# Neighbour averages as two float32r products of split rows

**Profiler page.** The page is one execution under the profiler, slowest core; times in us unless marked ns, Lnnn a source line. Parts: engine busy times, 40 slices in busy tenths (PEclk is TensorE's granted clock), DMA queues, the critical chain, the costliest instruction groups (busy, mean ns, idle before and its releaser), DMA issues. The chain is left out here.

```text
span 4098.0 us, 47338 instructions
## 1 busy us (share of the span) xinstructions
PE 3118.7 (76%) x13799; PEld 2350.2 (57%) x13800; DVE 2064.2 (50%) x5095; ACT 772.4 (19%) x1562; POOL 1143.2 (28%) x1204
## 2 busy tenths in 40 slices
PE   3899979979989645999939954667667676776596
PEld 2577768868877533888825533545445454553384
DVE  7999923323334450000056634666666666665144
ACT  0122212222222331233303310000000000003131
POOL 3700000000000024000040034666666666620304
PEclk8999989989999756999969975777767677776798
DMA  2722255534420014122133223344344443413123
GB/s 77 286 96 96 96 135 129 129 104 130 130 82 0 1 50 130 59 69 77 56 78 127 116 90 98 108 112 120 106 113 119 113 123 113 123 36 100 59 84 98
DMA packets 321692, 406.51 MB, mean 99 GB/s; under 512 B 42535, under 2 KB 261521, under 8 KB 318129
## 3 DMA queue, kind: packets, MB, share of 16 engines
q1 hardware_dynamic: 249536, 227.87, 17.8%
q0 software_dynamic: 55792, 159.24, 13.8%
q10 hardware_dynamic: 16256, 18.10, 1.4%
HBM read 282.57 MB, written 122.54 MB: 99 GB/s over the span
## 5 line engine op out<-in xcount | busy, mean ns | idle before, releaser
L496 PE MATMUL counts_acc<-onehot_lo,onehot_key 128*128 128x400 bf16 x2000 | 363.9, 338 | 48.8 <-DVE onehot_key L478 48.7
L2470 POOL DMA_INDIRECT relations_or_ring<-relation_rows,table_row x280 | 278.7, 995 | 426.9 <-SPq L2244 258.2
L475 DVE TENSOR_SCALAR onehot_lo<-node_ids,source_lo 128x800 bf16<-128x800 int16 x1000 | 357.9, 432 | 0.0
L496 PEld LDWEIGHTS counts_acc<-onehot_lo,onehot_key 128*128 128x128 bf16 x2000 | 268.4, 139 | 148.3 <-DVE onehot_key L478 88.1
L2610 PE MATMUL att_po<-att_near,att_onehotT 128*128 128x64 f32 x1568 | 242.4, 307 | 90.3 <-issue 83.2
L607 PE MATMUL agg_agg<-xn_or_ring,agg_slab 128*128 128x257 f32 x1250 | 278.8, 382 | 26.2 <-DMA agg_slab<-edge_counts 26.2
L607 PE MATMUL agg_agg<-x_gnn,agg_slab 128*128 128x257 f32 x1250 | 277.2, 381 | 19.5 <-DMA agg_slab<-edge_counts 19.5
L2470 POOL DMA_INDIRECT tables_or_ring<-relation_rows,table_row x252 | 249.0, 988 | 148.2 <-issue 72.9
L2470 POOL DMA_INDIRECT xn_or_ring<-relation_rows,table_row x252 | 251.1, 996 | 133.8 <-issue 71.7
L2610 PEld LDWEIGHTS att_po<-att_near,att_onehotT 128*128 128x128 f32 x1568 | 225.4, 222 | 99.8 <-issue 98.8
L607 PEld LDWEIGHTS agg_agg<-xn_or_ring,agg_slab 128*128 128x128 f32 x1250 | 238.7, 191 | 62.1 <-DMA agg_slab<-edge_counts 26.2
(11 more groups left out here) (507 smaller groups left out, 5127.4 us busy)
## 6 DMA issues: line engine op xcount, KB each, us to landing
agg_slab<-edge_counts SPq DMA_DIRECT2D x50, 1600.0 KB, 8.0
edge_counts<-counts_out SPq DMA_DIRECT2D x100, 400.0 KB, 2.3
relation_rows<-tables_or_ring SPq DMA_DIRECT2D x25, 1056.0 KB, 3.9
att_targets<-targets SPq DMA_DIRECT2D x28, 896.0 KB
wide_w<-L_ffn_W ACTq DMA_DIRECT2D x14, 1024.0 KB, 7.1
expert_rows_in<-blank_rows POOLq DMA_DIRECT2D x34, 256.0 KB
expert_rows_out<-blank_rows POOLq DMA_DIRECT2D x33, 256.0 KB
ffn_xin<-expert_rows_in SPq DMA_DIRECT2D x31, 256.0 KB
```

Source lines behind the costliest of these rows:

```text
L475: nc.vector.tensor_scalar(oh_lo[:, k, j, :], c.nodes[:, 0:LO], lo[:, ds(at + j, 1)], None, ALU.is_equal)
L496: mm = nc.tensor.matmul(acc[:, k, h, 0:HALF_LO], oh_key[:, k, :, j], oh_lo[:, k, j, h * HALF_LO:(h + 1) * HALF_LO], start=False, stop=Fals ...
L2470: self.nc.gpsimd.indirect_dma_start(self.slots[p % RING][:, j, :], None, self.rows_of, bass.IndirectOffsetOnAxis(ap=self.c.row[:, n:n + 1] ...
```

**Old kernel.**

| | before |
|---|---|
| time, median of 3 | 3807.23 us (3806.04 to 3809.34) |
| span of the profiled execution | 4098.0 us |
| TensorE matmul busy in it | 3118.7 us (76%) |
| VectorE busy | 2064.2 us (50%) |
| ScalarE busy | 772.4 us (19%) |
| GpSimd busy | 1143.2 us (28%) |
| DMA | 406.51 MB, mean 99 GB/s |

**Computes.**

```python
def _gnn_layer(x, row, col, W, b, g, beta):
    n = x.shape[0]
    neigh = x[col]
    agg = jax.ops.segment_sum(neigh, row, num_segments=n)
    deg = jax.ops.segment_sum(jnp.ones((row.shape[0],), x.dtype), row, num_segments=n)
    deg = jnp.maximum(deg, 1.0)[:, None]
    h = (x + agg / deg) @ W.T + b
    mu = jnp.mean(h, axis=-1, keepdims=True)
    var = jnp.mean(jnp.square(h - mu), axis=-1, keepdims=True)
    hn = (h - mu) * jax.lax.rsqrt(var + EPS) * g + beta
    return jax.nn.silu(hn)
row, col = (edge_index[0], edge_index[1])
x = _gnn_layer(x, row, col, W0, b0, g0, beta0)
x = _gnn_layer(x, row, col, W1, b1, g1, beta1)
...
xn = _layernorm(x, axis=-1)
x = x + _L0_gnn_ref(xn, edge_index, ...) + _L0_mix_ref(xn[None], ...)[0]
```

**Modification.** The rows are split into a high part, rounded to float32r, and a low part, the difference. Each block of the slab is multiplied with both, in float32r, into the same PSUM sum. The counts are stored twice, rounded to float32r and whole. For up to 32 targets with an in-degree of at least 4097 a new stage, `heavy_targets`, fetches the whole counts of their rows as sources, stores what the rounding left as a table of 64 rows, and one more product per tile adds them, with the chosen rows picked at the start of each `aggregate`. The new stage also loads the weights. The slabs now lie over `x_residual` and over the normalised rows, and the second layer loads the input rows again. The rows are normalised tile by tile within the counting. (`XW` is 258, `SEL` is 32, `HEAVY` is 4097.)

```diff
 # count_edges, GpSimd
+                for t in range(NT):
+                    if t:
+                        pl.wait_ge(turned, t + 1)
+                        pl.wait_ge(low, t)
+                    nc.gpsimd.tensor_scalar(rows_n, c.x[:, t, :], c.row_mean[:, t:t + 1],
+                                            c.row_rstd[:, t:t + 1], ALU.subtract, ALU.mult).then_inc(normed, 1)
+                    clear(t)
+                    pl.wait_ge(high, t + 1)
+                    nc.gpsimd.tensor_tensor(c.lo0[:, t, :], rows_n, c.hi0[:, t, 0:D].bitcast(F32), ALU.subtract
+                                            ).then_inc(low, 1)
...
 # count_edges, ScalarE and SyncE, one window
+                    nc.scalar.copy(rounded[:, k, :, :], acc[:, k, :, 0:HALF_LO])
+                    nc.scalar.copy(per_key[:, ds(w, 1)], acc[:, k, 1, HALF_LO:HALF_LO + 1])
                     nc.scalar.copy(out[:, k, :, :], acc[:, k, :, 0:HALF_LO]).then_inc(evac, 1)
...
-                    sp.dma_start(counts[ds(w * CW, CW), :].rearrange("d (h n) -> (d h) n", n=LO),
-                                 out[:, k, :, :].rearrange("p a n -> p (a n)")).then_inc(stored[k], 16)
+                    for rows, kept_as in ((counts, rounded.bitcast(F32)), (whole, out)):
+                        sp.dma_start(rows[ds(w * CW, CW), :].rearrange("d (h n) -> (d h) n", n=LO),
+                                     kept_as[:, k, :, :].rearrange("p a n -> p (a n)")).then_inc(stored[k], 16)
...
+def heavy_targets(g, c, per_key, whole, rest, sel, ones_of, weights):
...
+                nc.gpsimd.indirect_dma_start(rows, None, whole, bass.IndirectOffsetOnAxis(ap=index[:, 0:1], axis=0)
+                                             ).then_inc(rows_in, 16)
...
+                sp.wait_ge(low_s, 1)
+                for k in range(2):
+                    sp.dma_start(rest[k * SEL:(k + 1) * SEL, :], rows).then_inc(stored, 16)
...
+                act.wait_ge(rows_in, 16)
+                nc.scalar.copy(high, rows).then_inc(high_s, 1)
...
+                for i in range(4):
+                    mm = nc.tensor.matmul(pin[:, 0:NT], fold[:, (3 - i) * CW:(7 - i) * CW], per_key[:, i::4],
+                                          start=i == 0, stop=i == 3)
...
+                for b in range(NT):
+                    mm = nc.tensor.matmul(pid[0:SEL, 0:1], sel[:, b, 0, :].bitcast(F32), ids[:, b:b + 1],
+                                          start=b == 0, stop=b == NT - 1)
...
+                nc.vector.tensor_tensor(rows, rows, high.bitcast(F32), ALU.subtract).then_inc(low_s, 1)
...
 # aggregate, SyncE and TensorE, one tile
+                    sp.dma_start(slab_rest[:, b, :].bitcast(F32), rest[:, ds(t * P, P)]).then_inc(loads[b], 16)
...
                     for k in range(NT):
-                        mm = nc.tensor.matmul(pa[:, b, 0:D + 1], slab[:, b, k * P:(k + 1) * P],
-                                              xn[:, k, 0:D + 1], start=(k == 0), stop=(k == NT - 1))
-                    mm.then_inc(agg, 1)
+                        nc.tensor.matmul(pa[:, b, 0:XW], slab[:, b, k * P:(k + 1) * P], hi[:, k, :],
+                                         start=(k == 0), stop=False)
+                        nc.tensor.matmul(pa[:, b, 0:D], slab[:, b, k * P:(k + 1) * P], lo[:, k, :],
+                                         start=False, stop=False)
+                    nc.tensor.matmul(pa[:, b, 0:XW], slab_rest[:, b, :], chosen, start=False, stop=True).then_inc(agg, 1)
...
 # aggregate, TensorE, at the start
+                for n, rows in enumerate((hi, lo)):
+                    for b in range(NT):
+                        mm = nc.tensor.matmul(pc[0:2 * SEL, n, 0:rows.shape[2]], sel[:, b, :, :].rearrange("p a k -> p (a k)"),
+                                              rows[:, b, :], start=b == 0, stop=b == NT - 1)
...
 # aggregate, VectorE, one tile
-                        in1=tile_of(xn, t), op0=ALU.mult, op1=ALU.add).then_inc(staged, 1)
+                        in1=tile_of(hi, t).bitcast(F32), op0=ALU.mult, op1=ALU.add))
+                    nc.vector.tensor_tensor(st[:, b, :], st[:, b, :], tile_of(lo, t).bitcast(F32), ALU.add
+                                            ).then_inc(staged, 1)
...
 # aggregate, ScalarE: at the start of the second layer, and after silu in the first
+                    act.dma_start(add_to[:, 0:NT - 1, :], x[0:(NT - 1) * P, :].rearrange("(t p) d -> p t d", p=P)
+                                  ).then_inc(rows_in, 16)
...
-                        nc.scalar.activation(tile_of(dst, t), h[:, b, :], ACT.Silu).then_inc(out_s, 1)
+                        act.wait_ge(low, t + 1)
+                        nc.scalar.activation(z[:, b, :], h[:, b, :], ACT.Silu).then_inc(out_s, 1)
+                        act.wait_ge(out_s, t + 3)
+                        nc.scalar.copy(tile_of(dst[0], t), z[:, b, :]).then_inc(high, 1)
...
 # aggregate, GpSimd, in the first layer
+                        nc.gpsimd.tensor_tensor(tile_of(dst[1], t), z[:, b, :], tile_of(dst[0], t).bitcast(F32),
+                                                ALU.subtract).then_inc(low, 1)
```

More of the change, by code:

```diff
@@ L21 @@
 I16 = mybir.dt.int16
+F32R = mybir.dt.float32r
 ALU = mybir.AluOpType
@@ L65 @@
 HALF_LO = LO // 2
+XW = D + 2
+SEL = 32
+HEAVY = 4097
 assert GRP * ROWS == NC and NPART * PART == NC and PH <= P
@@ L151, in sb, with over @@
     def sb(self, ctx, name, shape, dt=F32):
+        self.at[name] = -(-self.nc.sbuf_base // 32) * 32
         return ctx.enter_context(self.nc.sbuf_tensor(name, shape, dt))[(slice(None),) * len(shape)]
+    def over(self, other, name, shape, dt=F32):
+        return self.nc.alloc_sbuf_tensor_at(name, shape, dt, offset=self.at[other])[(slice(None),) * len(shape)]
     def ps(self, ctx, name, shape, dt=F32):
@@ L541, in stage @@
                     act.wait_ge(normed, t + 1)
-                    act.wait_ge(turned, t + 1)
-                    nc.scalar.copy(rows_st, tile_of(c.xn, t)).then_inc(staged, 1)
+                    nc.scalar.copy(tile_of(c.hi0, t), rows_n).then_inc(high, 1)
                 def keep(t):
@@ L562, in _ @@
                 tiles(sp, NCW, window)
                 for s in stored:
-                    sp.wait_ge(s, 16 * (NCW // 2) + 16)
-def aggregate(g, name, c, counts, xn, wt, bias, gain, shift, dst=None, add_to=None, bounds=None, following=()):
+                    sp.wait_ge(s, 32 * (NCW // 2) + 32)
+def heavy_targets(g, c, per_key, whole, rest, sel, ones_of, weights):
     nc = g.nc
     with ExitStack() as ctx:
-        slab = g.sb(ctx, f"{name}_slab", [P, 2, NT * P])
+        fold = g.sb(ctx, "heavy_fold", [P, 7 * CW])
+        tri = g.sb(ctx, "heavy_tri", [P, P])
+        ones = g.sb(ctx, "heavy_ones", [P, P])
+        flag, ids = (g.sb(ctx, f"heavy_{n}", [P, NT]) for n in ("flag", "ids"))
+        few = g.sb(ctx, "heavy_few", [P, 4, NT])
+        index = g.sb(ctx, "heavy_index", [SEL, 1], I32)
+        rows = g.sb(ctx, "heavy_rows", [SEL, NP])
+        high = g.sb(ctx, "heavy_rounded", [SEL, NP], F32R)
+        pin = g.ps(ctx, "heavy_in", [P, MMN])
+        prank = g.ps(ctx, "heavy_rank", [P, MMN])
+        pid = g.ps(ctx, "heavy_id", [P, MMN])
+        (const_in, ones_s, link_s, in_s, flag_s, rank_s, sel_s, id_s, index_s, rows_in, high_s, low_s, stored, w_in,
+         fill_s) = (
+            g.sem(f"heavy_{n}") for n in ("constants_in", "ones", "chain", "in_degrees", "flagged", "ranked", "selected",
+                                          "ids_out", "index", "rows_in", "rounded", "rest_ready", "rest_stored",
+                                          "weights_in", "filled"))
+        with nc.Block() as block:
+            @block.gpsimd
+            def _(pl):
+                nc.gpsimd.memset(ones, 1.0).then_inc(ones_s, 1)
+                nc.gpsimd.memset(ones_of.bitcast(F32), 1.0).then_inc(fill_s, 1)
+                pl.wait_ge(index_s, 1)
+                nc.gpsimd.indirect_dma_start(rows, None, whole, bass.IndirectOffsetOnAxis(ap=index[:, 0:1], axis=0)
+                                             ).then_inc(rows_in, 16)
+                pl.wait_ge(rows_in, 16)
+                pl.wait_ge(fill_s, 1)
+            @block.sync
+            def _(sp):
+                sp.dma_start(fold, g.io["c_fold"]).then_inc(const_in, 16)
+                sp.dma_start(tri, g.io["c_tri"]).then_inc(const_in, 16)
+                for dst, src in weights[0::2]:
+                    sp.dma_start(dst, src).then_inc(w_in, 16)
+                sp.wait_ge(low_s, 1)
+                for k in range(2):
+                    sp.dma_start(rest[k * SEL:(k + 1) * SEL, :], rows).then_inc(stored, 16)
+                sp.wait_ge(stored, 32)
+                sp.wait_ge(w_in, 16 * len(weights))
+            @block.scalar
+            def _(act):
+                for dst, src in weights[1::2]:
+                    act.dma_start(dst, src).then_inc(w_in, 16)
+                act.wait_ge(rows_in, 16)
+                nc.scalar.copy(high, rows).then_inc(high_s, 1)
```

(81 more changed lines are left out.)

78 lines of the change are left out of this document (48 added, 30 removed).

**Predicted.** The prediction took TensorE to bound the two neighbour-average layers, and the slab load to set 8.3 us per tile after the change. Tiles at -222 us plus 35 us of added work gave -187 us: 3620 us, range 3580 to 3690.

**Effect.** The kernel now needs 4.5% less time.

The kernel takes 3638.23 us after the change (3637.11 to 3640.56, 4 runs) against 3806.89 us before (4 runs): a ratio of 0.9554, 95% interval 0.9541 to 0.9568, 168.7 us less. The forecast was 3620 us, with a range of 3580 to 3690 us.

A forecast was written before the change was run, and what follows sets the result against it.

The forecast's parts named there:

- the load of the next slab: Neighbour-average layers: a 1600 KB slab at about 200 GB/s takes 8.0 to 8.3 us, setting 8.3 us per tile.
- the other loop that the prediction found close: Neighbour-average layers: ScalarE's loop per tile takes 7.5 us, plus another copy of 0.4 us in the first layer.
- The failed step: Layer products: a float32r matmul is one pass at twice an fp32 record's columns per time; product about 5.5 us.
- 222 us foreseen: Both layers of 25 tiles: each tile falls from 12.75 to 8.3 us, -222 us in all.
- The rival that was named: Layer products: float32r takes as long as an fp32 pass, tile stays 12.75 us, kernel 3842 us; chance of slower 0.06.
- the second copy of each window on ScalarE and the doubled stores: Counting: paced by VectorE, with ScalarE busy for 97 us, so two more copies and doubled stores hide: +3 us.
- the serial chain between counting and the first product: Stage before the first product: in-degrees, rank, ids, gather, rounding, subtraction and store add about +18 us.
- the picking of the chosen rows: Start of the layers' products: picking hides mostly behind the first slab, +2 us.
- The reload of 3.2 MB of rows: Second layer's start: rows load again beside its first slabs, +12 us at the slab's rate.
- -222 + 35 = -187 us: Whole kernel: -222 us from the tiles, +35 us from chain 18, reload 12, counting 3 and picking 2.

The follow-up runs named there:

- first trace of the kernel before: The original profile trace of the kernel before the change, unedited: 4098 us long, 291 us longer than its timed runs.
- second trace of the kernel before: The kernel before the change, run again with no edit: one time of 3803.36 us, and a trace of 3801.7 us.

**Why the prediction was right, and where a step failed.**

**The main cause.** The kernel is 168.7 us faster because the neighbour sums, on which TensorE was the limit, now take two float32r matmuls per block, 0.12 us apart, where the fp32 product took two passes 0.217 us apart. A tile of 128 targets went from 12.75 to 8.28 us, and the two layers of 25 tiles give back 225 us. With one fp32 product per block put back, and all else of the change kept, a tile took 13.2 us and the kernel 3885.55 us, 76 us above the kernel before. So the product carries the gain, and the rest of the change, taken together, is cost.

**The tile's time: the size was right, the limit was not.** The prediction had 8.3 us per tile, set by the load of the next slab, with TensorE needing only 7.4 us. The tile is 8.28 us, but TensorE itself sets it: with 13 of 25 blocks loaded, a slab landed in 4.9 instead of 7.6 us and the tile stayed at 8.2 to 8.3 us, and ScalarE, the other loop that the prediction found close, waits 1.5 to 1.6 us per tile for TensorE. The failed step was to price a float32r matmul at half of an fp32 record's spacing, 0.108 us, and the extra product as one more of them. Matmuls start 0.12 us apart, 50 of them in 6 us, the products of a tile span 6.22 us, and 0.31 us more pass between the start of the rest product and the turn; with 1.75 us for turn and projection (in which TensorE waits 0.5 us for ScalarE's copy) that is the whole tile. TensorE's time was put too low and the slab was made the limit, and the two errors met at the same number by luck: 222 us foreseen, 225 measured. The Trainium skill, "TensorE: Matmul & The Clock Gate", section "Wait — 56ns, not 53.3ns?", has back-to-back matmuls start N / 2.4 GHz plus about 2.5 ns apart at the full clock. By that figure 257 columns would take about 110 ns, an estimate; the float32r matmuls here, each with a weight load of its own, start about 119 ns apart, and the measurement decides. What makes the difference was not tried.

**The rival that was named**, that a float32r matmul takes as long as an fp32 pass, is out: 0.12 against 0.217 us.

**Counting: the step that failed.** The prediction let the second copy of each window on ScalarE and the doubled stores hide, for 3 us, because ScalarE was busy for only 97 of 442 us. Counting ends 27.5 us later (540.2 against 512.7 us for the last one-hot product; 21.6 us by the longer first trace of the kernel before). ScalarE's busy share was the wrong thing to look at: VectorE paces the counting, and over the counting VectorE's busy time rose from 437.0 to 452.4 us and its idle time by about 12 us.
- The second copy, taken out first, gave back 12.8 us. With both stores made from one copy, the kernel took 3625.76 us, the counting ended 12.8 us earlier, and VectorE's idle time before its windows fell from 20.6 to 9.5 us. How a copy on ScalarE delays VectorE is not shown. VectorE waited for TensorE only once before a window, for 1.1 us. It reads three registers from a table at the start of each window, but their times don't follow its idle time: without the second copy the median of the second load fell from 861 to 552 ns while that of the first rose from 764 to 880 ns, and before the change the second load took 312 ns beside as much idle time (9.1 us).
- The second store, taken out next, gave back 10.9 us: the kernel took 3614.33 us. VectorE's idle time before windows fell from 9.5 to 4.6 us and its busy time from 451.0 to 445.0 us. The one-hots' busy time fell by 12.2 us (367.4 to 355.2 us), but the first instruction of a window now took 331 instead of 232 ns, 9.9 us in all, and GpSimd's subtraction 3.8 instead of 0.8 us. So with one store GpSimd waits for longer, and VectorE loses less beside it. The Trainium skill, "SBUF — State Buffer", section "Who interferes with whom", says that VectorE and GpSimd share a pair of ports and that "Issue order, not op shape, decides who blocks"; these rows fit that. Why a second store turns that order was not tried.
- These two prices are steps of one order, with GpSimd's subtraction in place, and the 3.8 us that they leave of the 27.5 us are no price of that subtraction. With both copies and both stores kept, the subtraction left out and all rows normalised first, VectorE's busy time in the counting fell from 452.4 to 439.5 us, close to the 437.0 us before the change. So most of VectorE's added busy time goes with GpSimd's arithmetic beside it. The kernel still got slower (3650.25 us), as VectorE's idle time before windows rose from 20.6 to 35.6 us; ScalarE made one more small copy per tile there, so what the subtraction costs in the kernel's time stays open.

**The new stage and the reload: right in kind.** The prediction put the serial chain between counting and the first product at 18 us and the picking of the chosen rows at 2 us, mostly hidden behind the first slab; together they cost 19.4 us. The timeline after the change shows the chain: in-degrees, gather, rounding, subtraction, store, the first slab's load, and TensorE's wait for the picked rows.

```profile
549.33 1.90 PE L648 MATMUL heavy_in<-key_counts,heavy_fold 128*128 128x25 f32 x8 [8.78 <-DMA heavy_tri<-c_tri]
...
559.44 0.97 POOL L620 DMA_INDIRECT heavy_rows<-edge_counts_whole,heavy_index  x1 [12.90 <-DVE heavy_index L683]
563.77 2.86 ACT L642 CAST heavy_rounded<-heavy_rows 32x3200 fp32r<-32x3200 f32 x1 [21.55 <-DMA heavy_rows<-edge_counts_whole,heavy_index]
566.66 3.48 DVE L685 TENSOR_TENSOR heavy_rows<-heavy_rows,heavy_rounded 32x3200 f32<-32x3200 f32 x1 [7.51 <-ACT heavy_rounded L642]
570.17 0.82 SPq L633 DMA_DIRECT2D edge_counts_rest<-heavy_rows  x2
576.24 0.44 SPq L719 DMA_DIRECT2D slab<-edge_counts  x1
...
585.65 0.36 PE L734 MATMUL agg_agg<-xn_high,slab 128*128 128x258 f32 x1 [1.50 <-DVE agg_chosen L774]
```

The picking did not hide: the first product waited 1.50 us for the picked rows (last line), and with half of each slab loaded it came no earlier.

The reload of 3.2 MB of rows beside the second layer's first slabs was put at 12 us and cost 8.9 us (at the 200 GB/s that the prediction had for the slab, 3.2 MB alone would be 16 us). From the issue of that layer's first slab load to its first product 20.3 us passed (806.89 to 827.17), against 11.7 us before (873.25 to 884.95). TensorE's idle time just before that product is no further price: it was 11.9 us, and 19.0 us before the change. The layer's first products ran at a granted clock of 0.50 in both kernels (828 to 832 us here, 885 to 889 us in the second trace of the kernel before).

**The sum.** Foreseen: -222 + 35 = -187 us. Measured up to the mixing: -225 + 56 = -169 us, and -168.7 us in the timed runs. That these two agree so closely is in part luck: the two traced runs differ by only 162.8 us in their times (3803.36 and 3640.56 us), as the one before the change was 6.1 us shorter behind the mixing's start. The miss of 18 us is the counting, less the 3 us each that the tiles and the reload came out better.

**What to carry to other kernels.**

Where TensorE sets the pace with fp32 products, a split into two float32r products took a little over half the time here (6.0 against 10.84 us per tile), with as many weight loads. Count the tile after it from the spacing of the matmuls, and look which engine's loop comes next. Before extra copies and stores are called hidden, look at the pacing engine's idle time before each round of its work, and at how long its own instructions take beside a neighbour's, not at the busy share of the engine that gets the extra work. An extra copy and an extra store that looked hidden cost 23.7 us here.

**What the runs showed that was not expected.**

- Float32r matmuls of 258 and 256 columns start about 0.119 us apart at the full granted clock, while at a granted clock of 0.50 (828 to 832 us) they start 0.214 us apart, which is 257 columns at 1.2 GHz. So half the clock costs a factor of 1.8 here.
- A register load on VectorE's queue takes about 300 ns at the least, and its median can be far above that: the second load of a window went from 312 ns before the change to 861 ns after it, and to 552 ns with one copy at the same stores (226 GB/s from 200 to 300 us, against 219), where the first load took 880 instead of 764 ns. What delays the loads, the rows don't show.
- GpSimd's subtraction of 128 x 256 elements takes 0.7 to 0.8 us with two stores per window and 3.8 us with one. The one-hots' busy time over the counting moves the other way by 12 us, and the time of the windows' first instructions moves with it by 10 us.
